# One load of 25 weight indices per group, and a first pass of TensorE's loop that skips the lots

### What is the reference?

```python
# x: 32 images, 32 channels, 32 x 32 pixels, fp32
x = x + conv_moe(group_norm(x))          # group norm with one channel per group

def conv_moe(x):
    patched = patchify(pad(x), 8)        # 25 patches per image, (32, 10, 10) each: 800 patches
    feat = patched.mean(axis=(2, 3))
    logits = feat @ Wg + bg              # 8 experts
    probs = softmax(logits)
    routing = one_hot(argmax(logits)) * probs
    outs = [relu(conv3x3(patched, Wexp[e]) + bexp[e]) for e in range(8)]
    combined = einsum('ne,encij->ncij', routing, outs)
    return unpatchify(combined)[..., :32, :32]
```

### Which lines change?

Each engine now reads all 25 of its group's indices into registers at once, after the wait for IDX, and each lot takes its five from them. GpSimd's part of IDX begins at element 32, as before, and IDX is 64 elements long. TensorE's loop has nine turns, 0 to 8. In turn 0 each lot's block is jumped over by a branch, and the first gates and picks stand inside the loop behind lots 2, 3 and 4, each in a branch that only turn 0 takes.

```diff
-INDICES = POOL_AT + LOTS * POOL_PAIRS
+INDICES = 2 * POOL_AT
...
-C_OWN, C_CODE, C_SPAN, C_HOME, C_PAIR, C_BIAS, C_END = 0, 256, 264, 296, 496, 556, 564
+C_OWN, C_CODE, C_SPAN, C_HOME, C_PAIR, C_BIAS, C_END = 0, 256, 264, 296, 496, 560, 568
...
         def _(pool):
-            def copies(g, lot):
+            def copies(g, lot, picked):
                 at = g * LOTS + lot
-                index = pick_rows(pool, g, POOL_AT + lot * POOL_PAIRS, POOL_PAIRS)
+                index = picked[lot * POOL_PAIRS:(lot + 1) * POOL_PAIRS]
...
                 pool.wait_ge(index_ready, g + 1)
+                picked = pick_rows(pool, g, POOL_AT, LOTS * POOL_PAIRS)
                 for lot in range(LOTS):
-                    copies(g, lot)
+                    copies(g, lot, picked)
...
-            def copies(g, lot):
+            def copies(g, lot, picked):
                 at = g * LOTS + lot
-                index = pick_rows(act, g, lot * ACT_PAIRS, ACT_PAIRS)
+                index = picked[lot * ACT_PAIRS:(lot + 1) * ACT_PAIRS]
...
                     act.wait_ge(index_ready, g + 2)
+                    picked = pick_rows(act, g + 1, 0, LOTS * ACT_PAIRS)
                     for lot in range(LOTS - 1):
-                        copies(g + 1, lot)
+                        copies(g + 1, lot, picked)
...
-            pe.wait_ge(small_loaded, 16 * 2)
-            pe.wait_ge(first_gates_ready, 1)
-            logits()
-            pe.wait_ge(first_pick_ready, 1)
-            picks()
-            pe.wait_ge(first_gates_ready, 2)
-            logits()
-            pe.wait_ge(ones_loaded, 16)
-            pe.wait_ge(first_loaded, 16)
-            with nc.tensor.Fori(1, GROUPS + 1) as turn:
+            with nc.tensor.Fori(0, GROUPS + 1) as turn:
                 for lot in range(LOTS):
...
+                    with nc.tensor.If(turn >= 1):
+                        pe.wait_ge(lower_loaded[lot], turn * LOWERS)
+                        pe.wait_ge(act_copied[lot], turn)
+                        pe.wait_ge(pool_copied[lot], turn)
+                        pe.wait_ge(bank_free[lot], turn)
+                        for i in range(LOT):
+                            last = conv(lot, i)
+                        last.then_inc(conv_done, 1)
...
+                    if lot >= 2:
+                        with nc.tensor.If(turn < 1):
+                            if lot == 2:
+                                pe.wait_ge(small_loaded, 16 * 2)
+                                pe.wait_ge(first_gates_ready, 1)
+                                logits()
+                            if lot == 3:
+                                pe.wait_ge(first_pick_ready, 1)
+                                picks()
+                            if lot == LOTS - 1:
+                                pe.wait_ge(first_gates_ready, 2)
+                                logits()
+                                pe.wait_ge(ones_loaded, 16)
+                                pe.wait_ge(first_loaded, 16)
```

More of the change, by code:

```diff
@@ L490, in _ @@
             act.wait_ge(index_ready, 1)
-            copies(0, 0)
+            picked = pick_rows(act, 0, 0, LOTS * ACT_PAIRS)
+            copies(0, 0, picked)
             write_windows(1)
-            copies(0, 1)
+            copies(0, 1, picked)
             exponent(1)
             root(2)
-            copies(0, 2)
-            copies(0, 3)
+            copies(0, 2, picked)
+            copies(0, 3, picked)
             for g in range(GROUPS):
-                copies(g, LOTS - 1)
+                copies(g, LOTS - 1, picked)
                 if 0 < g and g + 1 < GROUPS:
@@ L537, in conv @@
                 return last
-            pe.wait_ge(small_loaded, 16 * 2)
-            pe.wait_ge(first_gates_ready, 1)
-            logits()
-            pe.wait_ge(first_pick_ready, 1)
-            picks()
-            pe.wait_ge(first_gates_ready, 2)
-            logits()
-            pe.wait_ge(ones_loaded, 16)
-            pe.wait_ge(first_loaded, 16)
-            with nc.tensor.Fori(1, GROUPS + 1) as turn:
-                for lot in range(LOTS):
[L550 to L563, removed]
+            with nc.tensor.Fori(0, GROUPS + 1) as turn:
+                for lot in range(LOTS):
+                    with nc.tensor.If(turn >= 1):
[6 more added lines that the diff above has]
+                        last.then_inc(conv_done, 1)
+                        if lot == 1:
+                            pe.wait_ge(pick_ready, turn)
+                            pe.wait_ge(own_ready, turn)
+                            picks()
+                        if lot == LOTS - 1:
+                            pe.wait_ge(gate_ready, turn)
+                            logits()
[7 more added lines that the diff above has]
+                                pe.wait_ge(first_pick_ready, 1)
+                                picks()
+                            if lot == LOTS - 1:
+                                pe.wait_ge(first_gates_ready, 2)
+                                logits()
+                                pe.wait_ge(ones_loaded, 16)
+                                pe.wait_ge(first_loaded, 16)
```

### What did one profiled run look like?

One profiled execution on the slowest core, in us unless ns is written; L12 is line 12 of the kernel. 1 busy time (PEld: TensorE's weight loads), 2 busy tenths in 40 slices (PEclk: granted clock), 3 DMA queues, 4 the chain that ended last, 5 costly groups with the idle time before them and its releaser, 6 DMA issues.

```text
span 176.3 us, 11470 instructions
## 1 busy us (share of the span) xinstructions
PE 103.5 (59%) x4894; PEld 98.4 (56%) x4894; DVE 120.6 (68%) x271; ACT 89.8 (51%) x253; POOL 76.0 (43%) x236
## 2 busy tenths in 40 slices
PE   0001257854099766854839186795739494996920
PEld 0001256744099765744729186785739493995920
DVE  4897992168039993899239991799259932999374
ACT  2586151893678347923576365932684366058000
POOL 0870061894330355515670356331580357287500
PEclk9999999999759978996599957698896968799996
DMA  5994999859958999799979996899978997679703
GB/s 209 375 380 175 243 367 392 305 175 308 330 183 287 400 350 283 259 356 385 330 271 363 380 309 222 274 401 356 296 257 305 326 330 267 210 236 336 302 0 119
DMA packets 35537, 51.35 MB, mean 291 GB/s; under 512 B 29280, under 2 KB 29408, under 8 KB 34592
## 3 DMA queue, kind: packets, MB, share of 16 engines
q1 hardware_dynamic: 34224, 40.93, 69.5%
q10 hardware_dynamic: 1296, 10.24, 14.4%
HBM read 16.96 MB, written 14.43 MB: 178 GB/s over the span
## 4 chain that ended last, share of the span: by engine, by line
issue 22%; DMA 18%; PE 15%; DVE 14%; ACT 13%; ACTq 11%; SPq 2%; POOL 2%; POOLq 1%; DVEq 0%
PE conv_bank L535 14%; ACT WS L460 9%; ACTq L121 9%; DMA XG<-XG 7%; DVE BLK L341 7%; DMA XG<-windows 6%; DVE BLK L345 4%; DMA windows<-WIND 3%; DMA XT<-x 2%; POOL WS L226 1%; DVE YT L334 1%; ACTq L460 1%; SPq L150 1%; SPq L135 1%; PE pick_bank L524 1%
## 5 line engine op out<-in xcount | busy, mean ns | idle before, releaser
L535 PE MATMUL conv_bank<-XG,WS 128*32 128x64 f32 x4800 | 90.9, 246 | 14.8 <-issue 9.5
L226 POOL COPY WS<-WP 128x192 f32 x200 | 62.1, 359 | 84.1 <-issue 44.4
L535 PEld LDWEIGHTS conv_bank<-XG,WS 128*32 128x32 f32 x4800 | 86.6, 128 | 17.1 <-issue 10.3
L460 ACT COPY WS<-WP 128x192 f32 x200 | 54.7, 348 | 66.1 <-issue 36.8
L518 PE MATMUL logit_bank<-GATE,CONST 128*100 128x8 f32 x40 | 6.7, 278 | 34.1 <-DVE GATE L299 34.1
L518 PEld LDWEIGHTS logit_bank<-GATE,CONST 128*100 128x100 f32 x40 | 5.8, 221 | 35.5 <-DVE GATE L299 21.0
L334 DVE STREAM_TRANSPOSE YT<-conv_bank 128x320 f32<-128x320 f32 x40 | 19.1, 496 | 4.1 <-PE conv_bank L535 4.1
L341 DVE STREAM_TRANSPOSE BLK<-YT 128x1024 f32<-128x1024 f32 x8 | 18.4, 2303 | 1.1
L524 PE MATMUL pick_bank<-PROB,CONST 100*128 100x1 f32 x36 | 6.5, 284 | 16.3 <-DVE PROB L317 16.3
L524 PEld LDWEIGHTS pick_bank<-PROB,CONST 100*128 100x128 f32 x36 | 5.7, 227 | 17.5 <-DVE PROB L317 17.2
L441 ACT COPY WIND<-XN 128x2500 f32<-128x2500 f32 x6 | 14.4, 2396 | 0.2
(11 more groups left out here) (39 smaller groups left out, 58.2 us busy)
## 6 DMA issues: line engine op xcount, KB each, us to landing
XG<-XG SPq DMA_DIRECT2D x78, 247.5 KB, 4.3
XG<-windows SPq DMA_DIRECT2D x39, 250.0 KB, 4.2
windows<-WIND ACTq DMA_DIRECT2D x7, 1250.0 KB, 6.1
XT<-x SPq DMA_DIRECT2D x8, 512.0 KB, 4.7
out<-XT SPq DMA_DIRECT2D x7, 512.0 KB
XG<-ones SPq DMA_DIRECT2D x1, 1250.0 KB, 8.8
windows<-WIND ACTq DMA_DIRECT2D x1, 750.0 KB, 4.5
XG<-windows SPq DMA_DIRECT2D x3, 200.0 KB, 3.4
```

Source lines behind the costliest of these rows:

```text
L226: last = nc.gpsimd.tensor_copy(WS[:, at % RING, ACT_PAIRS + i, :], WP[:, bass.ds(index[i], PAIR)])
L460: last = nc.scalar.copy(WS[:, at % RING, i, :], WP[:, bass.ds(index[i], PAIR)])
L535: last = nc.tensor.matmul(o, WS[:, lot, i * 2 + b // 2, column:column + C], taps, start=kx == 0, stop=kx == TAPS - 1)
```

### What were the times without the change?

| what | before |
|---|---|
| median of three runs | 178.3 us |
| the profiled execution: time, span | 178.07 us, 176.3 us |
| busy: PE, DVE, ACT, POOL | 59%, 68%, 51%, 43% of the span |
| packets of DMA queue q1 and of q10, share of 16 engines | 69.5% and 14.4% |
| chain that ended last: issue, DMA, PE, DVE, ACT, ACTq | 22%, 18%, 15%, 14%, 13%, 11% |
| ScalarE's index load (TENSOR_LOAD), 40 of them: shortest, median, longest | 542, 1642, 4499 ns |
| PE's convolutions, idle for "issue" between 28 and 50 us | 9.1 us in 4 waits |

### What happened to the run time?

New time over old: 0.9735, so faster.

The changed kernel takes 173.9 us, the median of ten runs (172.32 to 176.36), beside 179.4 us for the kernel before (ten runs, 176.93 to 182.14). The ratio is 0.9735 with a 95% interval of 0.9684 to 0.9787: 2.7% faster, some 4.7 us. Forecast were 12.3 us. The ratio sets the faster runs of each kernel against each other, so it gives less than the 5.5 us between the two medians, and the profiled executions of the changed kernel (176.39 us, 2.5 us above its median) and of the kernel with the single load alone (178.13 us, 3.1 us above) are among the slower ones. So the span of the changed kernel's profile is not set against that of before; where inside it the time passes is what is read here.

What follows compares the result with a forecast made beforehand. The prediction took the DMA engines, busy 0.88 to 0.97 of the middle stretches, as the bound. Gains of 8.5 us (groups), 3 us (first turn) and 1 us (last group) gave 178.3 - 12.5, about 166 us, between 159 and 174.

Steps and rivals of the forecast that it cites:

- ScalarE's idle times between lots close: Mid-run, ScalarE's waits between lots 0 to 3 (2.57, 0.85, 1.15 us) go with one load per group: 4.6 us.
- One load of 25 costs up to 1 us more than one of 5: Index load at each group's start: reading 25 values at once takes up to 1 us more.
- the ways to 180 us: Jumps fetch code in first logits' path, branches cost PE tenths per lot, load of 25 costs five loads; slower: 0.06.
- 1.7 us less per group, as the DMA engines allow no more: Middle groups: circle could close 4 to 5 us earlier, busy DMA engines allow 1.7 us, five times: 8.5 us.
- TensorE's waits for code in its first turn are worth 3 us: First turn: PE waits 9.1 us for code; the jumping pass removes this, only 3 us counted as DMA is busy.
- The last group gives 1 us more: End of the run: the last group, with little DMA traffic, gains 1 us more.

### Why was the prediction wrong?

The direction was right and the size was not: forecast were 166 us, 12.3 us faster, and measured were 2.7%, some 4.7 us. That 173.9 us still lies inside the forecast's 159 to 174 us is owed to the width of the range, as three of the steps below failed. The main cause of the gain is the single load of 25 indices per group. With it alone the kernel before took 0.9765 of its time, and with both parts 0.9735. TensorE's extra first pass alone gave 1.0045. The gain stayed small mainly because that load, behind a large write, took 5.9 us instead of some 2.7 us, and because the lead of ScalarE was met by transfers at the end.

- **ScalarE's idle times between lots close.** Right in itself, but little came of it. The waits of 2.57, 0.85 and 1.15 us between the copies of a group are gone, and twenty copies run in one stretch of 5.16 us. That a wait shown as one for TensorE (1.15 us) was really one for an index load is borne out too: a load of 1.74 us began at 105.1 us and ended just ahead of the copy at 106.97 us, and the wait went with the loads. But the weights came hardly earlier. Counted from the exponent that opens a round (ScalarE's step on which the next selection hangs), the first copies of the five steady rounds began 6.7 to 7.6 us in before the change and 10.1 to 12.6 us after it, and the fourth lot's copies ended after 17.0 us before and 16.8 us after, in the mean. Of 0.9 us that a round gained, 0.7 us lie behind the fourth lot, where the fifth needs no load of its own any more.
- **One load of 25 costs up to 1 us more than one of 5.** This step failed: it cost some 4 us more. Before the change a group's first load, of five indices, took 1.75 us (at 96.4 us); the load of 25 takes 5.9 us in the median, up to 7.5 us. The number of indices alone does not make it so. With ScalarE's write of the next windows (1.25 MB to DRAM) issued behind the load, and not 1 us ahead of it, the same load took 2.2 us. In the changed kernel a write issued at 71.22 us lands 6.9 us later, at 78.1 us, and the load that began at 72.2 us ends at 79.1 us. Before the change it was a group's second load that ran until the write had landed: 3.4 us for five indices at 98.7 us, with a write issued at 95.3 us that landed at 101.4 us. The first one, begun 1 us behind the issue, was through in 1.75 us. Which part of the chip the load and the write share is not shown. With five indices per group, used for all lots, the loads took 1.6 us and the kernel 0.9547 of the time before: the price of the load is some 3.4 us of the missing gain, and the other 4 us lie in the steps below. The prediction had named a load of five times the price among the ways to 180 us; it came out at over three times, and the kernel still gained. The Trainium skill ("Runtime: NRT & Kernel Launch", "Instruction fetch mechanics") gives about 200 ns per register even for bulk loads, where it speaks of the runtime's own register loads. If that held for these loads from SBUF, an estimate for 25 by that page would be 5 us. This case's traces come near it with the write ahead of the load (5.9 us, 234 ns each) and not with the write behind it (2.2 us, 90 ns each).
- **1.7 us less per group, as the DMA engines allow no more.** The size came out at half, 0.9 us, because of the load's price. The five rounds between the exponents take 95.8 us before, 91.25 us after, and 86.8 us with loads of five, which is 1.8 us per group. That transfers limit these rounds is borne out: with half of each shifted copy left out, and loads of still 5.3 us, they took 87.0 us.
- **TensorE's waits for code in its first turn are worth 3 us.** This step failed. The waits of 2.53 and 4.68 us did vanish with the pass, as forecast; with the pass alone the first turn's logits ran 7.4 us earlier. But then TensorE waited up to 3.72 us for weights behind an index load, and the next exponent came 2.1 us later than before, and the kernel's time did not fall (1.0045). The lead of 4.65 us that the changed kernel has by then is mostly the loads' work: with the loads alone it was 3.7 us.
- **The last group gives 1 us more.** This step failed, and it weighs most in the traces. From the last exponent to the end the kernel needs 27.9 us before and 35.4 us after, so 7.5 of 9.2 us of lead are given back in the profiled pair. With loads of five this stretch took 36.8 us, and with the write behind the load 37.8 us. The packets of the transfers take the same 147.9 us of the DMA engines as before, and SyncE's queue waits 48.0 us for windows to land instead of 36.0 us. With half of each shifted copy left out that stretch was 28.9 us and the whole kernel 0.9283 of the time before. The prediction held the DMA engines to be a limit in the middle and counted the end as free of them; there the share is low (0.46 in the last 19 us), but what is in flight arrives in series: read, wait for landing, shift, convolve. In the chain that ended last this stretch had no transfer before the change; after it, a read of 3.77 us and a shifted copy of 4.39 us stand in front of the last convolutions.

Not shown is whether the order of SyncE's queue or the rate of the engines is the larger part of that end. That the transfers made it longer than before is read from the chains; only that they hold the changed kernel there was shown by a run.

### What carries over to other kernels?

Price a register load by what is in flight when it starts: look at putting it ahead of a large write from the same core, and at what that delay does to the write. Here the load fell from 5.9 to 2.2 us that way and the kernel took as long as without it, because the writes came 5 to 7 us later in their rounds. A wait in one engine's timeline (here 9.1 us of "issue" on TensorE) may be worth nothing while another engine's chain ends later; look one round on and see what that engine would wait for next. When an engine that was in front of the DMA chain is sped up, follow the lead through to the end of the program, not only through the steady rounds.

### What did the runs show of the hardware?

- A load of 25 registers from SBUF took 1.7 to 2.5 us with the windows write issued behind it, and 4.6 to 7.5 us in six of eight groups with the write issued 1.0 to 1.5 us ahead of it. All six end within about 1 us of the write's landing. The other two, with no write ahead of them, took 1.9 and 2.3 us. ScalarE's and GpSimd's loads, issued at the same time, are alike (5.86 and 5.91 us in the median).
- The two longest stops of TensorE's first turn (2.53 and 4.68 us) each came after a stretch of 127 matmuls with their weight loads. Behind that turn the kernel before has only two waits of this kind, 0.3 us together. A pass that jumps over all lots removed the stops. The branches around each lot stay, with about 0.3 us of "issue" on TensorE in front of 15 lots (total, times, longest):

```profile
PE conv_bank L538 <- issue: 4.9, 15, 0.5
```
